# Unread products at slots of their own on TensorE in the first and last pair, single-instruction substitution, new order tables

**Profile.** How to read it: one execution, slowest core, us unless ns; L and a number is a source line. 1 busy time by engine, 2 the same in 40 slices (tenths; PEclk the granted TensorE clock), 3 DMA queues, 4 the chain that set the end, 5 groups by cost and what they waited for, 6 DMA issues and landing times.

```text
span 768.9 us, 28908 instructions; the slowest of 8 cores (761.5 to 768.9 us)
## 1 busy us (share of the span) xinstructions
PE 689.9 (90%) x12092; PEld 604.9 (79%) x12092; DVE 637.5 (83%) x1669; ACT 601.3 (78%) x1531; POOL 189.9 (25%) x136
## 2 busy tenths in 40 slices
PE   9754696999979999999998999998999999899797
PEld 8643575878878888888888788888888888788587
DVE  5889777688988999989998899898999898874544
ACT  1453787889879999899999898989899988867131
POOL 1003150314132323232323233333323231210000
PEclk9685788999999999999999999999999999999999
DMA  7011323122221323222222232313131321013910
GB/s 227 13 69 28 111 53 88 17 68 52 74 68 65 72 71 72 71 72 71 72 70 72 56 87 58 84 45 98 30 113 50 93 68 33 17 44 87 274 61 8
DMA packets 112082, 55.34 MB, mean 72 GB/s; under 512 B 81712, under 2 KB 105648, under 8 KB 109904
## 3 DMA queue, kind: packets, MB, share of 16 engines
q1 hardware_dynamic: 111952, 53.50, 26.0%
HBM read 49.01 MB, written 4.46 MB: 70 GB/s over the span
## 4 chain that ended last, share of the span: by engine, by line
PE 38%; DVE 23%; ACT 18%; issue 6%; DMA 6%; SPq 5%; POOL 4%; ACTq 0%; DVEq 0%; POOLq 0%
PE bank L645 6%; PE bank L833 4%; PE bank L840 4%; SPq L506 4%; PE bank L655 4%; DVE cacc L1331 3%; POOL am L1520 3%; ACT am L995 3%; DVE pg L1365 3%; ACT vp L1028 3%; DVE xg L1368 3%; PE bank L715 2%; DMA nt<-diagonal_blocks 2%; PE bank L603 2%; DVE rr L1396 2%
## 5 line engine op out<-in xcount | busy, mean ns | idle before, releaser
L1331 DVE SCALAR_TENSOR_TENSOR cacc<-xpad,cw,cacc 128x1024 f32<-128x1024 f32 x96 | 128.5, 1340 | 0.1
L1520 POOL TENSOR_TENSOR am<-am,lt 128x1024 f32<-128x1024 f32 x32 | 83.9, 2625 | 140.9 <-ACT am L995 115.9
L645 PE MATMUL bank<-h_hi,w_hi 128*128 128x512 f32 x192 | 71.3, 454 | 18.2 <-POOL w_lo L1512 12.9
L840 PE MATMUL bank<-st,kT 128*128 128x128 f32 x448 | 78.0, 297 | 7.0 <-DVE st L1410 5.5
L1396 DVE SCALAR_TENSOR_TENSOR rr<-bank,tab,vp 128x128 f32<-128x128 f32 x224 | 67.6, 343 | 19.3 <-PE bank L840 18.3
L974 ACT ACTIVATE xpad<-bank 128x512 f32<-128x512 f32 x96 | 58.4, 609 | 28.8 <-PE bank L645 28.1
L995 ACT ACTIVATE am<-bank,sj 128x128 f32<-128x128 f32 x256 | 71.7, 430 | 9.1 <-PE bank L715 6.1
L1206 DVE TENSOR_TENSOR_SCAN lt<-lt,cst 128x512 f32<-128x512 f32 x64 | 75.6, 1203 | 0.0
L840 PEld LDWEIGHTS bank<-st,kT 128*128 128x128 f32 x448 | 61.3, 191 | 14.4 <-DVE st L1410 7.9
L1410 DVE SCALAR_TENSOR_TENSOR st<-st,tab,bank 128x128 f32<-128x128 f32 x192 | 57.8, 341 | 17.3 <-PE bank L833 17.0
L1040 ACT ACTIVATE km<-bank,wl 128x128 f32<-128x128 f32 x224 | 64.6, 400 | 7.5 <-PE bank L757 7.5
(11 more groups left out here) (223 smaller groups left out, 1647.0 us busy)
## 6 DMA issues: line engine op xcount, KB each, us to landing
lt<-decays SPq DMA_DIRECT2D x16, 1024.0 KB, 4.8
wq<-in_L_attn_W_qkvz SPq DMA_DIRECT2D x16, 768.0 KB, 5.5
wo<-in_L_attn_W_out SPq DMA_DIRECT2D x16, 256.0 KB, 3.1
diagonal_blocks<-am SPq DMA_DIRECT2D x128, 16.0 KB, 1.7
nt<-diagonal_blocks SPq DMA_DIRECT2D x16, 128.0 KB, 2.2
block_inverses<-xg SPq DMA_DIRECT2D x16, 128.0 KB, 1.7
xd<-block_inverses SPq DMA_DIRECT2D x128, 16.0 KB, 2.3
am<-in_L_ffn_we SPq DMA_DIRECT2D x2, 1024.0 KB, 9.9
```

Source lines behind the costliest of these rows:

```text
L645: last = PE.matmul(b[:, :], w[:, k, col - KCOL:col - KCOL + 128], h[:, k, 512 * q:512 * (q + 1)], start=(i == 0), stop=(i == len(parts) - 1))
L840: PE.matmul(STEP[h][:, 0:C], keys[:, c, :], st[:, h, :], start=True, stop=True).then_inc(ks_full.sem, 1)
L1331: V.scalar_tensor_tensor(out=cacc[1 + h][:, :], in0=xpad[1 + h][:, j:j + T], scalar=taps[:, 2 + h, j:j + 1], in1=cacc[1 + h][:, :], op0=AL ...
L1520: P.tensor_tensor(own, own, decay, ALU.mult).then_inc(am_ready.sem, 1)
```

**Starting point.**

- median of 3 runs: 782.73 us (778.42 to 784.82)
- profiled execution: 770.64 us
- its span, slowest core: 768.9 us (all cores 761.5 to 768.9)
- mean granted clock of TensorE, by core: 0.946 to 0.963
- TensorE busy: 689.9 us, 90%
- VectorE busy: 637.5 us, 83%
- ScalarE busy: 601.3 us, 78%
- GpSimd busy: 189.9 us, 25%
- 220 to 600 us: TensorE, VectorE, ScalarE busy: 363.03, 347.59, 350.22 of 380 us, clock 1.00
- 20 to 140 us: TensorE's waits for ScalarE's squares at L707: 11.4 us in 3 waits, longest 6.8
- 20 to 140 us: its waits at L645 for the weights that GpSimd splits (L1512): 12.9 us in 2 waits, longest 7.6
- behind the last pair: VectorE writes the normed rows (L1452), TensorE turns them (L881): from 732.10, 0.41 us; from 734.95, 0.38 us

**Computes.**

```python
h = _layernorm(x) * (1 + ca) + sa
qkvz = h @ W_qkvz; ba = h @ W_ba
conv = _silu(sum(xp[:, j:j + T, :] * conv_w[:, j] for j in range(4)))
...
def step(S, inp):
    q_t, k_t, v_t, a_t, b_t = inp
    S = S * a_t[..., None, None]
    err = jnp.einsum('bhkv,bhk->bhv', S, k_t)
    v_new = (v_t - err) * b_t[..., None]
    S = S + k_t[..., None] * v_new[..., None, :]
    return (S, jnp.einsum('bhkv,bhk->bhv', S, q_t))
...
og = o * _silu(z)
og = og * rsqrt(mean(og * og) + EPS) * norm_weight
x = x + ga * (og @ W_out)
x = x + gb * moe(_layernorm(x) * (1 + cb) + sb)
```

**Change tried.**

- `idle_start` and `idle_end` are new parts of TensorE. Each does two products of 128x128 by 128x256 that nothing reads. 15 of `idle_start` stand in the list of pair 0, 12 of `idle_end` in that of pair 15. Those of `idle_start` write the output bank, those of `idle_end` take a bank of the first ring, and the part that next takes it does not wait for them, as nothing reads them.
- Ahead of the lists, one unread product of 128 columns stands before six of the eight waits for a normed row block, and before each chunk of the gate projection.
- The substitution becomes 30 parts of one instruction each. The instructions and their operands are the same.
- All numbers of the five tables are new.
- `kt` waits for the silu of its keys by itself, as the order no longer implies it.

```diff
 PE_SLOTS = {
+    "idle_start": (-606.977, -407.8109, -371.8275, -137.7519, -114.4668, -106.792, -96.1921, -3.0084, 22.1106,
+        22.5268, 23.7847, 36.2226, 125.3904, 127.7324, 272.732),
+    "idle_end": (307.0956, 307.9502, 314.2309, 354.3146, 384.9622, 425.302, 427.8808, 452.0369, 453.4154, 690.3403,
+        692.361, 695.6906), "gate_rows": (-398.0431,), "decays_turned": (-348.225,), "products_turned": (-95.5048,),
+    "k": (44.7821, 58.0077), "v0": (67.7101, 71.2463), "nk": (97.1249,), "kk": (108.9019, 109.3849),
...
 }
...
 DVE_SLOTS = {
...
-    "q_conv": (136.6679, 139.5852, 144.4942), "kq": (161.8785,), "substitute": (144.8527, 155.7409, 167.1632),
+    "substitute": (141.5456, 141.7212, 142.1485, 147.957, 150.9928, 151.6007, 153.679, 153.679, 153.679, 153.679,
+        153.679, 153.679, 153.679, 153.679, 153.679, 158.1449, 158.1768, 160.0996, 163.6117, 167.5824, 167.6936,
+        167.7159, 167.7381, 167.7381, 167.7381, 167.7381, 167.7381, 167.7381, 167.7381, 167.7381),
...
 }
...
 
 FIRST = ("gate_rows", "decays_turned", "products_turned", "exps", "decay", "gates", "residual_gates", "softplus", "beta",
-         "products", "tables")
+         "products", "tables", "idle_start")
+
+LAST = ("idle_end",)
 
 
 def order(slots):
 
     parts = [(n * SLOTS + at, n, i, name, j) for n in range(NP) for i, (name, ats) in enumerate(slots.items())
-             if "@" not in name and (n == 0 or name not in FIRST)
+             if "@" not in name and (n == 0 or name not in FIRST) and (n == NP - 1 or name not in LAST)
              for j, at in enumerate(slots.get(f"{name}@{n}", ats))]
     return [(n, name, j) for _, n, _, name, j in sorted(parts)]
...
@@ -214,6 +234,7 @@
 
 
 A_PARTS, I_PARTS = ("k", "v0", "nk", "kk", "v1", "qz", "kq", "vt"), ("y0", "kt", "u0", "y1", "u1", "z0", "zt", "t1", "g", "xo")
+IDLE_PARTS = ("idle_end",)
 A_BANKS, I_BANKS = 2, 3
 
 C_ID = 0
@@ -381,7 +402,7 @@
                    "u1": p_done, "z0": z0_done, "zt": zt_done, "t1": t1_done, "g": g_done, "xo": xo_done}
 
         banks, before = {}, {}
-        for parts, ring in ((A_PARTS, A_RING), (I_PARTS, I_RING)):
+        for parts, ring in ((A_PARTS + IDLE_PARTS, A_RING), (I_PARTS, I_RING)):
             fills = [fill for fill in order(PE_SLOTS) if fill[1] in parts]
             for i, fill in enumerate(fills):
                 banks[fill] = ring[i % len(ring)]
@@ -597,10 +618,10 @@
         @block.tensor
         def _(pe):
 
-            def keep_warm(count, weights, columns):
+            def keep_warm(count, weights, columns, width=2 * C):
 
                 for _ in range(count):
-                    PE.matmul(OB[:, 0:2 * C], weights, columns, start=True, stop=True)
+                    PE.matmul(OB[:, 0:width], weights, columns, start=True, stop=True)
 
             pe.wait_ge(flag("warm_ready"), 1)
             keep_warm(18, rr[:, 0, :], rr[:, :, :])
@@ -619,11 +640,14 @@
                     b = bank[2 * k + q]
                     for c in range(4):
                         if k == 0:
+                            if c:
+                                keep_warm(1, ident, ident, C)
                             pe.wait_ge(flag("rows_normed"), 4 * q + c + 1)
                         last = PE.transpose(b[:, 128 * c:128 * (c + 1)], xs[:, 4 * q + c, 128 * k:128 * (k + 1)], ident)
                     last.then_inc(flag("rows_turned"), 1)
             pe.wait_ge(flag("wba_loaded"), 16)
             for c in range(NC):
+                keep_warm(1, ident, ident, C)
                 for k in range(KT):
                     pe.wait_ge(flag(f"hT_ready{k}"), c + 1)
                 for k in range(KT):
@@ -633,7 +657,7 @@
             def fill(n, part, j=0):
 
                 held = before[n, part, j]
-                if held is not None:
+                if held is not None and held[1] not in IDLE_PARTS:
                     read = drained[held[1]]
                     read.need(pe, held[0], (held[2] + 1) * read.per // full[held[1]].per)
                 return bank_of(n, part, j)
@@ -666,7 +690,12 @@
 
             def part(n, name, j):
                 keys, a = kT[n % 3], am[n % 2]
-                if name == "gate_rows":
+                if name in ("idle_start", "idle_end"):
+
+                    b = OB if name == "idle_start" else fill(n, name, j)
+                    for _ in range(2):
+                        PE.matmul(b[:, 0:2 * C], ident, cst[:, C_ID:C_ID + 2 * C], start=True, stop=True)
+                elif name == "gate_rows":
 
                     pe.wait_ge(flag("silu_c_spread"), 1)
                     pe.wait_ge(flag("wgate_loaded"), 32)
@@ -753,6 +782,7 @@
                 elif name == "kt":
 
                     b = fill(n, name, j)
+                    k_silu.need(pe, n, 1)
                     for c in range(4 * j, min(4 * j + 4, OWN)):
                         last = PE.transpose(b[:, C * (c % 4):C * (c % 4 + 1)], keys[:, c, :], ident)
                     last.then_inc(full["kt"].sem, 1)
@@ -1352,21 +1382,24 @@
                 elif name == "substitute":
 
                     block, inverse = nt[n % 2], xg[n % 2]
+                    i = j // 2
+                    rest = [128, i, BB - 1 - i]
                     if j == 0:
                         blocks_in.need(dve, n, 16)
                         inverses_stored.need(dve, n - 2, 16)
-                        V.tensor_scalar(inverse[:, :, :], block[:, :, :], -1.0, None, ALU.mult).then_inc(base.sem, 1)
+                        ins = V.tensor_scalar(inverse[:, :, :], block[:, :, :], -1.0, None, ALU.mult)
+                    elif j == 1:
                         base.need(dve, n, 1)
-                        V.memset(inverse[:, :, :].rearrange("p c t -> p (c t)")[:, 0:BB * BB:BB + 1], 1.0).then_inc(
-                            base.sem, 1)
-                    for i in ((1, 2, 3, 4), (5, 6, 7, 8), (9, 10, 11, 12, 13, 14))[j]:
-                        rest = [128, i, BB - 1 - i]
-                        base.need(dve, n, 2 * i)
-                        V.tensor_tensor(pg[:, 0:i, i + 1:BB], bc(inverse[:, 0:i, i:i + 1], rest),
-                                        bc(block[:, i:i + 1, i + 1:BB], rest), ALU.mult).then_inc(base.sem, 1)
-                        base.need(dve, n, 2 * i + 1)
-                        V.tensor_tensor(inverse[:, 0:i, i + 1:BB], inverse[:, 0:i, i + 1:BB], pg[:, 0:i, i + 1:BB],
-                                        ALU.subtract).then_inc(base.sem, 1)
+                        ins = V.memset(inverse[:, :, :].rearrange("p c t -> p (c t)")[:, 0:BB * BB:BB + 1], 1.0)
+                    elif j % 2 == 0:
+                        base.need(dve, n, j)
+                        ins = V.tensor_tensor(pg[:, 0:i, i + 1:BB], bc(inverse[:, 0:i, i:i + 1], rest),
+                                              bc(block[:, i:i + 1, i + 1:BB], rest), ALU.mult)
+                    else:
+                        base.need(dve, n, j)
+                        ins = V.tensor_tensor(inverse[:, 0:i, i + 1:BB], inverse[:, 0:i, i + 1:BB], pg[:, 0:i, i + 1:BB],
+                                              ALU.subtract)
+                    ins.then_inc(base.sem, 1)
                 elif name == "turn":
 
                     xd_in.need(dve, n, xd_in.per)
```

More of the change, by code:

```diff
@@ L54 @@
 PE_SLOTS = {
-    "gate_rows": (-405.7458,), "decays_turned": (-301.2221,), "products_turned": (-51.9325,), "k": (48.2102, 57.0573),
[39 rows of a table removed]
+    "idle_start": (-606.977, -407.8109, -371.8275, -137.7519, -114.4668, -106.792, -96.1921, -3.0084, 22.1106,
+        22.5268, 23.7847, 36.2226, 125.3904, 127.7324, 272.732),
+    "idle_end": (307.0956, 307.9502, 314.2309, 354.3146, 384.9622, 425.302, 427.8808, 452.0369, 453.4154, 690.3403,
+        692.361, 695.6906), "gate_rows": (-398.0431,), "decays_turned": (-348.225,), "products_turned": (-95.5048,),
[40 rows of a table added]
@@ L95 @@
 }
 ACT_SLOTS = {
-    "exps": (-339.9059,), "decay": (-195.2419,), "round": (37.4842,), "k": (54.3037, 69.01), "v0": (74.6748, 84.3785),
-    "k_silu": (92.9109,), "k_square": (96.737,), "kk": (105.7175, 106.0061, 110.0982, 115.5772),
[36 rows of a table removed]
+    "exps": (-400.8911,), "decay": (-126.8695,), "round": (39.2128,), "k": (45.5701, 72.5387),
+    "v0": (76.3131, 78.1713), "k_silu": (92.0639,), "k_square": (95.0485,),
[36 rows of a table added]
 }
 DVE_SLOTS = {
-    "gates": (-686.6848,), "residual_gates": (-187.9567,), "softplus": (-292.0116, -243.0116, -190.0816),
@@ L138 @@
-    "beta": (-587.3457,), "products": (-173.3477,), "tables": (29.8805,), "k_conv": (68.2497, 68.2536, 68.6091),
-    "nk": (90.2753, 91.0098, 91.1249), "decays": (79.5317, 81.2667, 89.8995, 91.4145), "wl": (108.8863,),
-    "v0_conv": (97.671, 116.006, 119.4216), "v1_conv": (135.235, 137.9012, 164.3731),
-    "q_conv": (136.6679, 139.5852, 144.4942), "kq": (161.8785,), "substitute": (144.8527, 155.7409, 167.1632),
-    "turn": (188.9416, 190.0252), "u0": (217.9082, 225.3901), "turn_again": (218.0199, 225.831),
```

(42 more changed lines are left out.)

**After the run.** Run time went down by 1.1%.

| | before | changed |
|---|---|---|
| median of five runs | 778.42 us (773.0 to 784.82) | 767.45 us (764.67 to 820.69) |
| ratio | | 0.9887, 95% interval 0.9838 to 0.9935 |
| spans of the cores in the profiled execution | 761.5 to 768.9 us | 750.1 to 765.2 us |
| mean granted clock, by core | 0.946 to 0.963 | 0.963 to 0.979 |

The account below looks back on a forecast made before the run. The prediction took TensorE as the limit in the middle stretch and its waits at lower clock as the cost at both ends. Terms 2.5 + 2 + 2 + 3 + 2, about 11 us off 782.7, gave 772 us, range 760 to 784.

Parts of the forecast that it names:

- The clock: Both ends of the kernel: unread products put into TensorE's waits should keep the upper of its two clock levels.
- the three stretches named: 20 to 28 us and 52 to 60 us at granted clock 0.50, and behind the last pair at 0.62.
- Gate projection, 2.5 us to be saved: First pair: gate projections took 5.35 us at half clock; whole clock would give back about half, 2.5 us.
- Behind the key squares, 2 us: First pair: key norms, turned products and key products, 4.05 us of the chain at half clock, would give 2 us.
- Projections between 68 and 105 us, 2 us: Projections of pair 0 and 1, partly at half clock, feed later stages; a higher clock estimated to give 2 us.
- Tail, 3 us: Behind last pair: seven unread products at full clock give 2.4 us, the output product before them some 0.7 us.
- New order and single instructions, 2 us: Single-instruction substitution lets other VectorE work in between, with no convolution needed between its steps; with new tables, 2 us.
- The strongest way to the other side: Unread products ahead of ready TensorE work, table 1 us worse for each of 12 pairs: 790 us; slower by over 1%, 0.11.
- The sum of 11 us: Whole kernel: terms 2.5 + 2 + 2 + 3 + 2, about 11 us off 782.7.

**Why the time fell by as much as was forecast, and by another route.**

**The main cause is the new order of the lists as a whole, and its gain appears while the first pairs are worked on.** With all unread products taken out of the changed kernel, two runs gave 0.9894 and 0.9861 of the kernel before; with them it was 0.9887. Over the executions that the ratios use, the mean span of the eight cores is 766.6 us in the kernel before (24 executions, 763.2 to 770.7), 752.0 in the new order without unread products (six, 750.0 to 753.8), and 755.0 in the changed kernel (six, 749.7 to 758.1). So the order is worth 14.6 us by these means, and the unread products give 3.0 of them back; the last two groups come from several chips and touch at 750.0 to 753.8, so the 3.0 is less sure than the 14.6. By the mean of the cores, the new order without unread products starts the recurrence of pair 3 at 243.1 us instead of 254.6, 11.5 us sooner, nothing of which is there at 92 us (91.2 against 91.6), and 3 us more come over the next ten pairs. 6.6 of the 11.5 are there at the first state copy of pair 0 (124.3 against 130.9).

The timelines of core 3 show what changes on the way there. Its difference, 11.5 us at the first state copy, is larger than the mean, as the core is the fastest of the new order's profile. GpSimd, then VectorE, of the kernel before:

```profile
98.64 5.64 POOL L1520 TENSOR_TENSOR am<-am,lt 128x1024 f32<-128x1024 f32 x2 [18.94 <-DVE lt L1206]
...
98.47 1.26 DVE L1331 SCALAR_TENSOR_TENSOR cacc<-xpad,cw,cacc 128x1024 f32<-128x1024 f32 x1
99.65 0.28 DVE L1379 TENSOR_TENSOR xc<-bank,xc 128x128 f32<-128x128 f32 x1
...
115.61 0.29 DVE L1358 TENSOR_SCALAR xg<-nt 128x256 f32<-128x256 f32 x1 [4.46 <-DMA nt<-diagonal_blocks]
...
130.36 0.77 DVE L1375 STREAM_TRANSPOSE xc<-xd 128x256 f32<-128x256 f32 x2 [1.61 <-DMA xd<-block_inverses]
...
132.21 0.47 DVE L1408 COPY st<-bank 128x128 f32<-128x128 f32 x2
```

and of the new order without unread products:

```profile
91.34 4.73 POOL L1550 TENSOR_TENSOR am<-am,lt 128x1024 f32<-128x1024 f32 x2 [16.20 <-DVE lt L1233]
...
93.62 0.29 DVE L1409 TENSOR_TENSOR xc<-bank,xc 128x128 f32<-128x128 f32 x1 [2.02 <-PE bank L676]
...
105.90 0.28 DVE L1387 TENSOR_SCALAR xg<-nt 128x256 f32<-128x256 f32 x1
...
120.71 0.51 DVE L1438 COPY st<-bank 128x128 f32<-128x128 f32 x2
...
122.28 0.43 DVE L1405 STREAM_TRANSPOSE xc<-xd 128x256 f32<-128x256 f32 x1
```

GpSimd's triangle of pair 1 waits for VectorE's decay products in both; it begins 7.3 us sooner in the second (4.2 by the mean of the cores, 93.9 against 98.1). So pair 1's blocks are there when VectorE gets to the substitution, where it sat 4.46 us before; over the eight cores this wait was 1.3 to 4.7 us, and in the new order it is 1.3 in one core and at most 0.2 in the others. And the first state copy of pair 0 stands ahead of the turn of pair 1's inverses, not behind a wait for their DMA. The Trainium skill, "PSUM — Partial Sum Buffer", section "Engine vs sequencer instructions", says that the queues of ScalarE, VectorE and GpSimd are strictly first in, first out. The trace agrees: VectorE ran nothing at all in those 4.46 us.

No single move that was tried carries it. In the stretch just shown, the decay products of pair 1 and two convolution steps were put back into the old sequence in the new order: GpSimd's triangle came at 98.2 us instead of 93.9 and the first state copy at 129.0 instead of 124.3, while the timed runs did not resolve the difference (764.86 against 761.76 us). Put into the old order, the same sequence gained nothing (777.77 against 774.68 us), as 7.0 us of new waits for TensorE took the place of the old one. The substitution in single instructions is a needed part of the new order and no gain alone: back in three blocks in the new order the kernel took 795.62 us (ratio 1.0259), and single instructions at their new numbers in the old order 792.08 us (1.0193). That the lists work only together is what these runs leave. Which other moves make up the rest wasn't tried, and what the tables of the middle pairs are worth by themselves was not measured either: a kernel with the old numbers for pairs 2 to 13 alone has no time, as its lists wait for one another in a circle.

Point by point, what was forecast:

- *The clock.* The claim was that unread products in the waits hold the upper level. They do so in part: in the three stretches named, 0.50, 0.50 and 0.62 became 0.80, 0.84 and 1.00, and the time at the lower level ahead of the first state copy fell from 53 to 31 us by the mean. The failed step is the next one, that this time is then saved: it reckoned an unread product in a wait as free. Nor did TensorE mostly wait at the ends, as the forecast had it; in the kernel before it was busy for 69% of 20 to 140 us and 83% of 700 to 744 us.
- *Gate projection, 2.5 us to be saved.* It took 5.35 us before and 5.3 after (22.57 to 27.87 us in core 0): its four records a block fell to 0.39 us at full clock, and 0.28 us of unread product stood before each of the eight blocks. With the turns of the row blocks ahead of it, which have unread products too, the stretch grew from 8.6 to 10.6 us. Minus 2.5 was plus 2.0.
- *Behind the key squares, 2 us.* The key products, half of this term, took 2.08 us before and 2.08 after, at the lower level both times. From the first squares on ScalarE to GpSimd's first triangle went 7.6 us before and 8.8 in both profiles of the new order without unread products (9.4 and 8.8 in the two of the changed kernel). Nothing was saved there.
- *Projections between 68 and 105 us, 2 us.* Their six column blocks took 14.5 us of TensorE before and 11.9 after by the mean, so the clock gave what was forecast. But from the start of the first to the end of the sixth it was 32.3 us before, 29.3 after and 29.1 in the new order without unread products: the order had that gain already. The four column blocks ahead of them, at 31 to 45 us, were not in the forecast and went from 9.6 to 11.8 us, with unread products of 1.12 and 0.86 us among them on the chain.
- *Tail, 3 us.* The seven products behind the last pair fell from 5.63 to 3.29 us, as forecast, and the stretch from the normed rows to the end by 1.7. But the same kind of product stood in the recurrence of the last pair, where a pair of them takes 0.86 us in a wait of about 0.5; half a step took 1.31 us instead of 0.93. With those products out, the stretch from the last pair's first state copy to the last output sum was 19.4 us instead of 21.5. Net nothing.
- *New order and single instructions, 2 us.* This is the term that was mis-sized. It was worth 14.6 us of mean span, as said above.
- *The strongest way to the other side* was an unread product ahead of work that is ready, and a table that fits the middle less well. The first happened: where VectorE turns pair 0's inverses, the three profiles with the start's products and the same order are at 93.9 to 96.4 us, the three without at 90.5 to 91.2. The second did not: the middle gained 0.3 us a pair. Its 790 us is not the sum of its terms either, as 12 us of middle pairs alone make 794.7 of 782.7.

The sum of 11 us met the measured 11 (778.42 to 767.45; 9 by the ratio) by luck, because two errors of opposite sign cancelled: an order worth seven times its term, and unread products that cost something where 9.5 us of gain were put on them. By the time alone, the unread products can't be told from nothing: the intervals with and without them overlap. That they cost in the first pair is shown by stages of the traces: without those of the start, the first state copy came at 124.1 us against 127.0 on the same chip, with 20 us more at the lower clock.

One loss was not looked at. In six of the eight cores of the changed kernel the clock falls to its lower level between about 665 and 692 us; in none of them does the first unread product of the last pair come before 694 us. Core 5 and core 2 of the same profile, each row a stretch with the busy us (count) of TensorE, its weight loads, VectorE, ScalarE and GpSimd, then clock, DMA share and GB/s:

```profile
675.00:680.00 5.00, 5.00 (x129) 3.91 (x130) 3.22 (x10) 1.84 (x5) 0.00 (x0) 0.50 0.02 7
680.00:690.00 10.00, 10.00 (x155) 9.24 (x150) 3.60 (x11) 6.31 (x18) 0.00 (x0) 0.50 0.01 2
...
```

```profile
675.00:680.00 5.00, 5.00 (x152) 4.48 (x153) 2.70 (x9) 4.24 (x14) 0.00 (x0) 1.00 0.01 3
680.00:690.00 10.00, 9.61 (x123) 8.80 (x114) 2.44 (x8) 6.66 (x15) 0.00 (x0) 1.00 0.38 106
```

From pair 14 to pair 15 core 5 took 35.3 us and core 2 28.3, and their spans are 759.7 and 750.1. In the 10 us before the fall, 665 to 675, TensorE was busy for 7.7 us in core 5 and for 8.4 in core 2. The six cores that fall have one long wait of TensorE each between 660 and 680 us, of 1.5 to 1.8 us, for nothing that the profile shows in cores 0, 3, 4, 5 and 7 and for VectorE's state in core 1, and the clock falls inside that wait or up to 0.9 us behind it. The two that do not fall, 2 and 6, have the same wait with 1.2 and 1.0 us. The two cores without the fall have the shortest spans of the eight. The time is that of the slowest core, so the fall in six of them costs part of the gain. It came with the new order, and without unread products too: with all of them left out, one core in either profile is at the lower level for 27.3 us of the stretch from 640 to 705 us and another for 10.2, and in the kernel before none is for more than 6.8.

**What to carry to other kernels.**

Put a product that nothing reads into a wait only if it is shorter than the wait, and look whether it then shows up in the chain of waits: a higher granted clock is not yet a shorter time. Ask of each stretch that a higher clock is to shorten whether the clock is up there at all. Where the start of a software pipeline is slow, look in the in-order lists for a wait on a DMA that stands ahead of ready work, and for the late producer behind it on another engine. Change such an order on all engines together, and measure by stages and by core; a single move copied from a good order into another can be worth nothing.

**What was not expected of the hardware.**

A granted clock of 0.81 over a long stretch, in some cores only. In the profile of the kernel without the start's unread products, core 1 and then core 3:

```profile
95.00:260.00 165.00, 157.91 (x3238) 138.78 (x3236) 149.03 (x390) 154.77 (x398) 45.91 (x31) 1.00 0.25 67
```

```profile
95.00:260.00 165.00, 162.00 (x2876) 144.57 (x2875) 136.44 (x349) 144.03 (x365) 41.17 (x30) 0.81 0.25 65
```

From the state copy of pair 1 to that of pair 2 core 3 took 44.1 us and core 1 38.8. The Trainium skill, "TensorE: Matmul & The Clock Gate", section "Seeing it yourself", names a peak-current limiter that takes a whole die to 13/16 of the clock once three of its cores run dense products. The level agrees with the row. The extent does not: cores 0 and 1 of the same die show no 0.81 in that stretch (they do from 724 us on), and the first profile of the changed kernel, with eight busy cores, shows no such stretch at all. Where it came it took neighbours: cores 4 and 5 in both profiles without unread products, 6 and 7 from 613 us on in the second profile of the changed kernel, and here 2 and 3 from about 92 us and 4 to 7 from about 115 to 122 us on.
